# A two-layer graph kernel: graphs of a pair stacked in the message layers' rows, degree as an extra column, weight set-up in steps, last pair's elementwise work on VectorE, another instruction order

**Profiler page.** The page is one execution under the profiler, slowest core; times in us unless marked ns, Lnnn a source line. Parts: engine busy times, 40 slices in busy tenths (PEclk is TensorE's granted clock), DMA queues, the critical chain, the costliest instruction groups (busy, mean ns, idle before and its releaser), DMA issues.

```text
span 686.2 us, 16674 instructions
## 1 busy us (share of the span) xinstructions
PE 630.5 (92%) x5883; PEld 438.1 (64%) x5885; DVE 594.7 (87%) x687; ACT 479.5 (70%) x942; POOL 388.1 (57%) x677
## 2 busy tenths in 40 slices
PE   7878999999999999999999999999999999998781
PEld 4556666666666666766666676676666676665541
DVE  5998888999999899999989999998989999988801
ACT  2665677787877777787777778777777778766411
POOL 2420638464746748464755847474674746464555
PEclk7999999999999999999999999999999999999996
DMA  4100001010000101010010101000010010000001
GB/s 133 32 2 13 28 6 36 5 36 6 21 17 13 36 14 35 12 36 14 4 35 12 36 13 36 12 22 17 12 39 26 5 30 12 1 10 1 9 0 23
DMA packets 22345, 14.61 MB, mean 21 GB/s; under 512 B 11768, under 2 KB 22138, under 8 KB 22266
## 3 DMA queue, kind: packets, MB, share of 16 engines
q1 hardware_dynamic: 20902, 13.26, 7.0%
q10 hardware_dynamic: 1364, 0.30, 0.2%
HBM read 11.46 MB, written 2.10 MB: 20 GB/s over the span
## 4 chain that ended last, share of the span: by engine, by line
PE 55%; DVE 21%; POOL 10%; issue 9%; ACT 2%; ACTq 1%; POOLq 0%; DVEq 0%
PE main_ps L536 20%; DVE ext L897 17%; PE pool_ps L485 5%; PE pool_ps L527 4%; PE pool_ps L611 3%; PE pool_ps L515 3%; PE pool_ps L576 3%; PE pool_ps L578 3%; PE pool_ps L577 3%; PE pool_ps L598 2%; POOL m_r L1146 2%; PE pool_ps L591 2%; POOL stats_h L1126 2%; POOL h L1136 2%; DVE table L909 2%
## 5 line engine op out<-in xcount | busy, mean ns | idle before, releaser
L897 DVE TENSOR_TENSOR ext<-main_ps,ext 128x1024 f32<-128x1024 f32 x384 | 469.1, 1222 | 48.6 <-PE main_ps L536 40.3
L536 PE MATMUL main_ps<-onehot,tab_t 32*128 32x256 f32 x3328 | 243.7, 403 | 20.6 <-DVE ext L897 16.9
L536 PEld LDWEIGHTS main_ps<-onehot,tab_t 32*128 32x128 f32 x3328 | 149.3, 184 | 80.7 <-DVE ext L897 54.8
L744 ACT ACTIVATE onehot<-pool_ps,mbias 128x512 f32<-128x512 f32 (+1 forms) x224 | 146.4, 656 | 47.0 <-PE pool_ps L527 46.4
L527 PE MATMUL pool_ps<-adjt_all,match 128*128 128x256 bf16 x448 | 87.7, 279 | 4.5 <-DMA mbias<-in_mbias 2.7
L909 DVE TENSOR_TENSOR table<-table,c_val 128x104 f32<-128x104 f32 (+3 forms) x128 | 83.6, 653 | 5.7 <-ACT c_val L695 5.4
L695 ACT ACTIVATE tab_t<-pool_ps 128x512 f32<-128x512 f32 (+1 forms) x128 | 66.2, 518 | 31.4 <-PE pool_ps L515 29.1
L515 PE MATMUL pool_ps<-ident,table 128*128 128x128 f32 x416 | 66.5, 286 | 3.8 <-ACT ms_t L695 3.3
L527 PEld LDWEIGHTS pool_ps<-adjt_all,match 128*128 128x128 bf16 x448 | 30.3, 97 | 58.5 <-ACT onehot L744 18.4
L515 PEld LDWEIGHTS pool_ps<-ident,table 128*128 128x128 f32 x416 | 47.0, 144 | 23.2 <-ACT ms_t L695 7.0
L1095 POOL TENSOR_SCALAR log_c<-log_deg 128x4 f32<-128x4 f32 x16 | 4.2, 262 | 101.5 <-ACT log_deg L795 101.4
(11 more groups left out here) (134 smaller groups left out, 1027.7 us busy)
## 6 DMA issues: line engine op xcount, KB each, us to landing
adj_f<-in_adj_tr SPq DMA_DIRECT2D x32, 256.0 KB, 2.8
x_t<-in_x_tr SPq DMA_DIRECT2D x32, 64.0 KB, 2.1
out<-y_out SPq DMA_DIRECT2D x16, 128.0 KB, 2.2
match<-in_match SPq DMA_DIRECT2D x1, 448.0 KB, 4.3
w_ext<-in_w_post ACTq DMA_DIRECT2D x2, 48.0 KB
w_ms<-in_w_post ACTq DMA_DIRECT2D x2, 48.0 KB
ident<-in_ident SPq DMA_DIRECT2D x1, 64.0 KB
w_sum<-in_w_post ACTq DMA_DIRECT2D x1, 48.0 KB
```

The costliest lines, as they stand in the source:

```text
L536: return pe.matmul(main_ps[:, at:at + N], tab_t[b][rows, i * P:(i + 1) * P], onehot[i // 2][rows, t * N:(t + 1) * N], start=True, stop=True)
L744: act.activation(onehot[d][:, 0:n], pool_ps[:, c:c + n], ACT.Relu, bias=mbias[:]).then_inc(emptied, 1)
L897: dve.tensor_tensor(ext[b][:], main_ps[:, c:c + 2 * BANK], ext[b][:], ALU.max).then_inc(folded, 1)
```

**Timings so far.**

| what | value |
|---|---|
| time, median of 3 | 687.73 us |
| the profiled execution: time, span | 688.13 us, 686.2 us |
| busy over the span: PE, DVE, ACT, POOL | 630.5, 594.7, 479.5, 388.1 us |
| 320 to 440 us: PE, DVE, ACT, POOL busy of 120 us | 116.02, 111.69, 92.38, 72.81 us |
| the same stretch, granted TensorE clock | 1.00 |
| 0 to 20 us: PE, DVE busy, granted clock | 15.35, 12.06 us, 0.74 |
| 660 to 687 us: PE, DVE, POOL busy, granted clock | 9.99, 2.95, 13.01 us, 0.77 |
| idle products (L474) ahead of the last `HT` | 29, from 653.86 us, over 6.59 us |

**Task.**

```python
# layer 0, per graph: a PNA convolution; adj is symmetric, 0/1, with self loops
h_mod = concat(x_i, x_j) @ W_pre + b_pre              # for every edge
deg   = adj.sum(-1)
mean  = (adj @ h_mod) / deg;  s2 = (adj @ h_mod**2) / deg
std   = sqrt(relu(s2 - mean**2) + EPS)
mx, mn = max / min of h_mod over the neighbours
m     = concat(mean, mx, mn, std)
y     = concat(x, m, m*log(deg+1)/4.86, m*4.86/log(deg+1)) @ W_post + b_post
h     = layernorm(x + y)
# layer 1, per graph: message passing and a GRU cell
m1  = relu(h @ W1 + b1);  m2 = relu(m1 @ W2 + b2)
msg = relu(adj @ m2)
r, z = sigmoid(...); n = tanh(i_n + r * h_n)          # gi = msg @ W_ih.T, gh = h @ W_hh.T
out = layernorm(h + (1 - z) * n + z * h)
```

**Patch.** Five things change.

- `m1_t` and the message products hold graph 0 of the pair in rows 0 to 63 and graph 1 in rows 64 to 127, with 256 columns in place of 512. `W2` becomes a block-diagonal 128x128 matrix, its bias comes from a second bf16 product, and the gates use one of two weight tiles by graph, as state and message lie in exchanged rows for the second graph. The tiles with four blocks are ordered by half and then by graph, so a pair is stored with two DMAs.
- The degree is column 129 of the neighbour-sum product, from a constant column of `c_sq`; the four bf16 products with `ones_col` per graph are gone.
- The loads of weights move from ScalarE's queue to the end of SyncE's; ScalarE issues three, and runs a small copy before it waits. Turning and summing the weights are steps in the two-bank ring (`W_TURN`, `W_GRU`, `W_SUM`), joining and centring them are steps of VectorE, and the bias rows are worked out on GpSimd.
- In the last pair the 128x256 elementwise operations (`LATE`, the two of `m2_rests` among them) are VectorE's and not GpSimd's.
- Every place in the order tables has another value (not shown).

```diff
+LATE = ("AMP", "ATT", "YPART", "YH", "H", "M2R", "MINUS", "PLUS", "ZPART", "RH", "NARG", "YO", "OUT")
+def late(n, q):
+    return n[0] in LATE and q.j == NPAIR - 1
...
@@ neighbour_sums
-                        pe.matmul(pool_ps[:, c + nh * N:c + nh * N + 2 * D], adj_fp[:, half, r],
-                                  c_sq[b][:, half, :], start=(half == 0), stop=(half == H - 1))
-                    for half in range(H):
-                        i = pe.matmul(pool_ps[:, c + nh * N + 2 * D:c + nh * N + 2 * D + 1],
-                                      adj_b[:, half, r], ones_col[:], start=(half == 0), stop=(half == H - 1))
+                        i = pe.matmul(pool_ps[:, c + nh * N:c + nh * N + 2 * D + 1], adj_fp[:, half, r],
+                                      c_sq[b][:, half, :], start=(half == 0), stop=(half == H - 1))
@@ h_transpose
-                for t in range(TB):
-                    i = pe.transpose(pool_ps[0:D, c + t * P:c + (t + 1) * P], h[:, t, :], ident[:])
+                for nh in range(H):
+                    i = pe.transpose(pool_ps[:, c + nh * P:c + (nh + 1) * P],
+                                     h[:, 2 * nh:2 * nh + 2, :].rearrange("p g d -> p (g d)"), ident[:])
@@ m1_product
-                pe.matmul(pool_ps[0:D, c:c + TB * P], w1_s[D:P, :], mh[D:P, :], start=True, stop=True
-                          ).then_inc(filled, 1)
+                for b in range(2):
+                    rows = slice(b * D, (b + 1) * D)
+                    i = pe.matmul(pool_ps[rows, c:c + N], w1_s[rows, :], mh[rows, b * N:(b + 1) * N],
+                                  start=True, stop=True)
+                i.then_inc(filled, 1)
@@ m2_product
-                for t in range(TB):
-                    i = pe.matmul(pool_ps[:, c + t * D:c + (t + 1) * D], m1_t[:, t * P:(t + 1) * P], w2_s[:],
-                                  start=True, stop=True)
+                for nh in range(H):
+                    o = pool_ps[:, c + nh * P:c + (nh + 1) * P]
+                    pe.matmul(o, m1_t[:, nh * P:(nh + 1) * P], w2_s[:], start=True, stop=False)
+                    i = pe.matmul(o, ones_p[:], b_parts[:, 4 * D:6 * D], start=False, stop=True)
@@ message
-                for b in range(2):
-                    for half in range(H):
-                        for n, part in enumerate(parts):
-                            i = pe.matmul(pool_ps[0:D, c + b * N:c + (b + 1) * N],
-                                          top(part[:, b * H + half, :]).rearrange("p n two -> p (n two)"),
+                for half in range(H):
+                    for n, part in enumerate(parts):
+                        for b in range(2):
+                            i = pe.matmul(pool_ps[(1 - b) * D:(2 - b) * D, c:c + N],
+                                          top(part[:, 2 * half + b, :]).rearrange("p n two -> p (n two)"),
@@ h_out, message_out (ScalarE)
-                copy(mh[D:P, :], pool_ps[0:D, c:c + TB * P]).then_inc(emptied, 1)
+                copy(mh[0:D, 0:N], pool_ps[0:D, c:c + N])
+                copy(mh[D:P, N:2 * N], pool_ps[D:P, c:c + N]).then_inc(emptied, 1)
...
-                act.activation(mh[0:D, :], pool_ps[0:D, c:c + TB * P], ACT.Relu).then_inc(emptied, 1)
+                act.activation(mh[D:P, 0:N], pool_ps[D:P, c:c + N], ACT.Relu)
+                act.activation(mh[0:D, N:2 * N], pool_ps[0:D, c:c + N], ACT.Relu).then_inc(emptied, 1)
@@ store
-                sp.dma_start(tiles[:, q(TB):q(TB) + TB, :], y_out[:]).then_inc(out_st, 16)
+                for b in range(2):
+                    sp.dma_start(tiles[:, q(2, b), :, :], graph(y_out[:], b)).then_inc(out_st, 16)
@@ ScalarE, ahead of its list (before: eleven loads of weights)
+            act.dma_start(w_tok[D:D + 1, D:2 * D], row(b_pre)).then_inc(first_in, 16)
+            act.dma_start(w_tok[0:D, 0:D], w_pre[D:2 * D, :]).then_inc(first_in, 16)
+            act.dma_start(w_tok[0:D, D:2 * D], w_pre[0:D, :]).then_inc(first_in, 16)
+            copy(blank[:, 1:2], blank[:, 0:1])
             act.wait_ge(v_pre, READY)
@@ TensorE's list
-                        if first(q, b, t):
-                            sum_weights()
-                    if name == "TP" and first(q, b, t):
-                        turn_weights()
+                    if name == "W_TURN":
+                        turn_weights(c, past)
+                    elif name == "W_GRU":
+                        turn_gates(c, past)
+                    elif name == "W_SUM":
+                        sum_weights(q, c, past)
@@ VectorE's list
+                for n, q in in_order(VECTOR_STEPS | GPSIMD_STEPS):
+                    if n in GPSIMD_STEPS and not late(n, q):
+                        continue
```

More of the change, by code:

```diff
@@ L165, in place @@
         return SPAN * j + (first_ if j == 0 else last_ if j == NPAIR - 1 else middle)
-    pairs = [(n, j) for j in range(NPAIR) for n in steps]
+    pairs = [(n, j) for j in range(NPAIR) for n in steps if j == 0 or n[0] not in WEIGHT_STEPS]
     return [(n, Pair(j)) for n, j in sorted(pairs, key=lambda p: place(*p))]
+LATE = ("AMP", "ATT", "YPART", "YH", "H", "M2R", "MINUS", "PLUS", "ZPART", "RH", "NARG", "YO", "OUT")
+def late(n, q):
+    return n[0] in LATE and q.j == NPAIR - 1
 POOL_STEP = {(n, q.j): k for k, (n, q) in enumerate(in_order(POOL_STEPS))}
@@ L257, in build @@
         w1_s = sb("w1_s", [P, D])
-        b1_s = sb("b1_s", [D, 1])
-        w2_s = sb("w2_s", [D + 1, D])
-        w_gru = sb("w_gru", [P, 4 * D])
+        b1_s = sb("b1_s", [P, 1])
+        w2_s = sb("w2_s", [P, 2 * D])
+        w_gru = [sb(f"w_gru{i}", [P, 4 * D]) for i in range(2)]
         gru_raw = sb("gru_raw", [96, 2, 2, D])
[L262 to L265, removed]
+        b_gru = sb("b_gru", [1, 6 * D])
+        b_res = sb("b_res", [1, 2, 6 * D])
+        b_row = sb("b_row", [1, 3, 6 * D], BF16)
+        b_parts = sb("b_parts", [P, 6 * D], BF16)
         ones_p = sb("ones_p", [P, P], BF16)
+        blank = sb("blank", [P, 2])
+        w_added = sb("w_added", [D + 1, 3 * D])
         zero = sb("zero", [P, 1])
@@ L277, in build @@
         c_val = [sb(f"c_val{i}", [P, NG * GS]) for i in range(2)]
-        c_sq = [sb(f"c_sq{i}", [P, H, 2 * D]) for i in range(2)]
+        c_sq = [sb(f"c_sq{i}", [P, H, 2 * D + 1]) for i in range(2)]
         a_tok = [sb(f"a_tok{i}", [P, H, D]) for i in range(2)]
@@ L338, in build @@
         weights_in = sem("weights_in")
+        layers_in = sem("layers_in")
+        gru_in = sem("gru_in")
+        ident_in = sem("ident_in")
+        bias_s = sem("bias_s")
         bias_ld = sem("bias_ld")
@@ L396, in adj_of, with graph, columns, amplified @@
             return adjt_all[:, q(2, b), :].rearrange("p (h n) -> p h n", h=H)
+        def graph(tile, b):
+            return tile.rearrange("p (h g) d -> p h g d", g=2)[:, :, b, :]
         def flat(tile):
             return tile[:].rearrange("p t d -> p (t d)")
+        def columns(c):
+            return c.unsqueeze(2).to_broadcast([P, TB, D])
+        def amplified(e, q):
+            e.wait_ge(emptied, through(later(pool_step(q, "U", 0), pool_step(q, "U", 1))))
+            e.wait_ge(log_s, q(1, 1))
+            if some(n := q(1)):
+                e.wait_ge(y_part_s, n)
+            e.tensor_tensor(u_amp[:], u_p[:, :, D:2 * D], columns(log_deg[:]), ALU.mult).then_inc(u_amp_s, 1)
@@ new lines, in attenuated, with first_part @@
+        def attenuated(e, q):
+            e.wait_ge(emptied, through(later(pool_step(q, "U", 0), pool_step(q, "U", 1))))
+            e.wait_ge(scalers_s, q(2, 2))
+            if some(n := q(1)):
+                e.wait_ge(y_h_s, n)
+            e.tensor_tensor(u_att[:], u_p[:, :, 2 * D:3 * D], columns(att[:]), ALU.mult).then_inc(u_att_s, 1)
+        def first_part(e, q):
+            if some(n := q(1)):
+                e.wait_ge(y_h_s, n)
+            e.wait_ge(u_amp_s, q(1, 1))
+            e.tensor_tensor(y_part[:], u_p[:, :, 0:D], u_amp[:], ALU.add).then_inc(y_part_s, 1)
@@ new lines, in first_sum, with first_norm @@
+        def first_sum(e, q):
+            if some(n := q(1)):
+                e.wait_ge(squares_h_s, n)
+                e.wait_ge(h_s, n)
+            e.wait_ge(y_part_s, q(1, 1))
+            e.wait_ge(u_att_s, q(1, 1))
+            e.tensor_tensor(y_h[:], y_part[:], u_att[:], ALU.add).then_inc(y_h_s, 1)
+        def first_norm(e, q):
+            if some(n := q(1)):
+                e.wait_ge(minus_s, n)
+                e.wait_ge(plus_s, n)
+            if some(n := through(pool_step(q.before(), "HT"))):
+                e.wait_ge(filled, n)
+            e.wait_ge(root_h_s, q(2, 2))
+            e.wait_ge(y_h_s, q(1, 1))
+            e.tensor_tensor(h[:], y_h[:], columns(stats_h[:, 2, :]), ALU.mult).then_inc(h_s, 1)
@@ new lines, in h_less_new, with h_and_new @@
+        def h_less_new(e, q):
+            if some(n := q(1)):
+                e.wait_ge(z_part_s, n)
+            e.wait_ge(h_s, q(1, 1))
+            e.wait_ge(n_new_s, q(1, 1))
```

(173 more changed lines are left out.)

314 lines of the change are left out of this document (122 added, 192 removed), and 37 rows, old and new, of tables (GPSIMD_STEPS, POOL_STEPS).

**Forecast.** VectorE and TensorE together were taken to bound the steady stretch. From 687.7 us, 15 for the pairs, 4 for the head and 4.5 for the tail were subtracted, giving 664 us, range 654 to 677.

**After the run.** The kernel now needs 3.8% less time.

The changed kernel takes 661.57 us (median of 4 runs, 660.79 to 662.67) against 687.64 us for the kernel before in the same comparison: a ratio of 0.9618, 95% interval 0.9600 to 0.9636. That is 26.1 us less. The forecast was 664 us, with a range of 654 to 677.

A forecast was written before the change was run, and what follows sets the result against it.

The forecast's parts named there:

- Both engines bound the steady stretch, and VectorE sets a floor near 37.2 us a pair: Steady pairs of about 39.2 us: lighter TensorE work pays until VectorE is full, 36.5 us busy plus 0.7 of gaps.
- About 2 us of TensorE are taken from a pair: Every pair: degree, message and adjacency products and two fewer transposes were summed to about 2 us less TensorE work.
- The degree's term: Every pair: eight one-column degree products with weight loads, near 0.1 us each, go from TensorE.
- The stacked terms: Every pair: half of the 512-column message product and up to half of twelve adjacency products go, if halves run together.
- Of 2 us, 1.0 reaches the end of each pair, the rest is kept by the folds and the new order.: Pairs: 1.0 us of the TensorE saving reaches the end of each, 15 us over 15 pairs.
- The discount of half: Pairs: of about 2 us saved on TensorE only 1.0 was counted, the folds and new order keeping the rest.
- The order might make folds wait 0.9 us more in each pair.: Rival: folds wait 0.9 us more a pair, 16 pairs lose 14 us, ending near 694 us; chance of slower 0.05.
- Head, 4 us.: Start: three DMA issues and an early table load let values leave near 7.2 us; 4 us with the weights' wait gone.
- Tail, 4.5 us, nothing of it ahead of the transpose of h.: End: VectorE operations give 2.7 us, products 1, GpSimd's clash 1, second store takes 0.3; little won before the h transpose.
- The 0.3 us for the second store: Tail: the second store was to take back 0.3 us of the gain.

**Why the prediction was right, and which of its terms were off.**

The main cause of the measured outcome is TensorE's time in the middle pairs. Thirteen of them fell from 512.0 to 493.3 us, 18.7 of the 27.0 us by which the spans differ. VectorE's folds wait for TensorE's select products, and these waits fell from 32.4 to 14.0 us over the 13 pairs. Four experiments show the cause. With only the new order and the old products, the 13 pairs took 515.0 us. With the new products in the old order they took 491.6 us. Adding the degree column to the new order took 4.5 us off, and the stacked layers 17.2 more (510.5 to 493.3 us, with the last pair still on GpSimd). And with the overlap of the adjacency products cut by 0.22 us a pair in the changed kernel they took 2.6 us longer, while VectorE's busy time stayed. A fifth agrees but is less clean: with useless products put back into the changed kernel (1.5 us more of TensorE's busy time a pair) they took 512.0 us again, but VectorE's busy time rose by 9.5 us as well.

**Both engines bound the steady stretch, and VectorE sets a floor near 37.2 us a pair.** Right as far as it went. The floor was not reached: in the middle of the run a pair went from 39.3 to 37.8 us, while VectorE was busy for 36.1 us of it and TensorE for 36.0. Folds still wait for products, 2.9 us in 120 where it was 6.9, and products now wait for folds as long (2.9 us, 1.5 before), so each engine still holds up the other. Why the rest of the idle time stays was not tried. The floor itself isn't fixed: VectorE's busy time in the 13 pairs was 472.7 us before, 468.6 after, and 462.6 with the new work in the old order, as its table steps met GpSimd more or less often.

**About 2 us of TensorE are taken from a pair.** Somewhat too much. Busy time fell by 2.1 us a pair, but 0.5 of that also came with the new order alone, where it gained nothing. With the order held the same the new work took 1.7 us off in the old order and 1.6 in the new one. By the lengths of the steps it is 0.62 us for the adjacency product, 0.37 to 0.42 for the first dense layer, 0.2 each for the transpose and the second dense layer, and 0.35 for the degree. The degree's term, 0.1 us for each of eight products with its weight load, was mis-sized: such a product was worth 0.04 us net. Most loads run beside other products, as the 13 pairs hold 494.7 us of products and 348.4 us of loads in 512.0 us. The stacked terms held. Two products on different rows and columns of the array, or on different columns, ran side by side: twelve products of 256 columns took 0.85 us where they had taken 1.47. The Trainium skill, "TensorEngine Tiling (Array Packing)", section "Key Properties", says that different tiles can load weights and multiply in parallel; the trace agrees, with these two numbers.

**Of 2 us, 1.0 reaches the end of each pair, the rest is kept by the folds and the new order.** This is the step that failed, by size. Over the 13 middle pairs it was 1.44 us a pair. The folds did not keep half. The new work took 22.0 us off TensorE's busy time in the old order and 20.4 off the 13 pairs; in the new order it was 20.9 and 21.7 us. When the adjacency step was made 0.22 us longer a pair grew by 0.20. So nine tenths or more of what TensorE loses or wins there arrives. The discount of half went with VectorE being 93% busy; but its idle time ahead of folds was spent almost wholly in waits for TensorE, and that share, 6.9 of 8.3 us in 120, was the better guide to how much could be had. In the forecast's sum the term was 15 us for 15 pairs; the same 15 pairs gave 19.8 us.

**The order might make folds wait 0.9 us more in each pair.** It did cost, but 3.0 us over 13 pairs with the old work and 1.7 us with the new, 0.1 to 0.2 a pair. With the old work it cost 6 us more outside them, 3.0 by the end of the first pair and 2.9 in the last two, where the places of some steps were set by hand. The direction of this rival was right in the middle pairs and its size was far off.

**Head, 4 us.** Too much for what lasts. The values left ScalarE at 7.71 us in place of 9.96 (7.2 was forecast), and the first fold started 5.8 us earlier. But the first pair's folds then took 40.4 us in place of 36.8, and at the first fold of the second pair 2.2 us were left. In that stretch VectorE now also centres the weights and has more table steps; it is busy for 38.8 of 40.4 us, against 33.5 of 36.8 before. Work that had stood ahead of the first fold had moved behind it. That isn't all of it: with the new order alone, and the weights handled as before, the first pair's folds took 41.8 us, there with more waits for TensorE. The 2.2 us are also uncertain: in a kernel that differs only in its last pair the first fold of the second pair came 1.4 us later, at a lower granted clock (0.93 against 0.99). Why the first pair doesn't keep more was not tried.

**Tail, 4.5 us, nothing of it ahead of the transpose of h.** Right: 5.0 us from the last fold on, 0.4 of them ahead of the transpose of h. With the last pair's elementwise steps back on GpSimd the kernel was 4.2 us slower, and 3.4 us longer from the last fold on. A step of 128x256 elements cost 0.42 us on VectorE against 0.73. The idle products ahead of the last transpose did hold the path, until 0.9 us after h had been written. Unforeseen was a table load of 1.28 us on ScalarE ahead of the last sigmoid, which gives back a quarter of the gain. It is the new order's: it stands there in every kernel with the new order, the one with the old work among them, and in neither of the two with the old order. The 0.3 us for the second store were near: from the last elementwise step's end to the end of the span it was 2.6 us in place of 2.4.

The total, 664 us forecast and 661.57 measured, is closer than its terms: the middle was worth 4.8 us more than was said and the head 1.8 us less. That these two partly cancel is luck.

What stays open is the share of collisions between VectorE and GpSimd. VectorE's busy time in the 13 pairs fell by 4.1 us, and of its steps only those of the tables became shorter; were each of these on the path, they would be 4.1 of the 18.7 us. The kernel with the new work in the old order had 6.0 us less still and was only 1.7 us faster, so most of such time doesn't seem to be on the path.

**What to carry to other kernels.**

- Where two engines are both over 90% busy, look at what the idle time of each waits for. Here VectorE was 93% busy, 6.9 of the 8.3 us that it stood idle ahead of folds were waits for TensorE, and nine tenths or more of the time taken from TensorE arrived; a discount by half was wrong. How this goes on when the idle time is nearly gone was not measured.
- A product of one column, with its own weight load, beside wide products was nearly free here (0.04 us); half-filled arrays were not. Layers of 64 features for two graphs took about 0.6 of their time when the graphs lay in different rows and columns of the array (0.63 us for 1.00), or in different columns (0.85 for 1.47).
- An order of instructions belongs to the work that it was made for. Here the new one lost 3.0 us on the old work in the middle pairs, and the gain would have been misread had the order and the work been changed in one experiment only.

**What the runs showed of the hardware.**

VectorE and GpSimd held each other up in steps where VectorE had two inputs from SBUF. In the kernel before, VectorE's table step of 128x208 (two inputs in SBUF) took 0.36 us with GpSimd idle:

```profile
355.55 0.36 DVE L909 TENSOR_TENSOR table<-table,c_val 128x208 f32<-128x208 f32 x1
...
371.36 0.92 DVE L909 TENSOR_TENSOR table<-table,c_val 128x208 f32<-128x208 f32 x1
```

The second one started 0.04 us after this step of GpSimd and took 0.56 us longer:

```profile
371.32 0.72 POOL L1184 TENSOR_TENSOR y_o<-z_part,h_plus_n 128x256 f32<-128x256 f32 x1
```

The other way round, GpSimd's `r_h` started beside a table step of 1.02 us and took 1.60 us:

```profile
377.49 1.60 POOL L1171 TENSOR_TENSOR r_h<-n_parts,rz 128x256 f32<-128x256 f32 x1 [1.13 <-ACT n_parts L787]
```

In the kernel after, it stands elsewhere and takes 0.73 us:

```profile
364.52 0.73 POOL L489 TENSOR_TENSOR r_h<-n_parts,rz 128x256 f32<-128x256 f32 x1 [5.44 <-ACT n_parts L937]
```

Before the change, 26 such steps started between 60 and 570 us. The 12 that started while GpSimd ran an instruction took 0.90 to 0.92 us, the 14 others 0.37. Not every GpSimd instruction does this: in the kernel after, 10 steps started beside one and took 0.39 us on average. The folds, which read one input from PSUM, took 1221 to 1224 ns in all kernels, whatever GpSimd did. The Trainium skill, "GPSIMD Engine Reference", section "Specifications", has GpSimd share its SBUF interfaces with VectorE and contend with instructions of two SBUF inputs; the trace agrees. In these rows the later one waited for most of the rest of the earlier one, 0.56 us of 0.68 and 0.87 us of 1.01. These collisions move with every shift in time: the smallest table step took 320 ns on average in the middle pairs of the changed kernel and 629 ns when only TensorE had been given more work.

The second surprise was that products on two column halves overlap even when the list has six of one and then six of the other: 1.07 us for the twelve, between 0.85 (alternating) and 1.47 (all on one half).
